# A transformer layer with eight experts on Trainium2: the copies of three weight slices move from DMA to VectorE

## What was changed

The copies leave SyncE's DMA queue. VectorE makes them with `tensor_copy`, each slice in three pieces of 2048 columns, one piece at the end of each of the steps 3 to 10 of a block (two in step 10), two blocks ahead; those for block 1 come before block 0. GpSimd issues `ahead` later: slices 0 and 1 in the steps 6 and 9 rather than 2 and 3, slice 2 in step 1 of the next block rather than step 4, and the rows of the finished block are added in step 3 instead of 1.

```diff
 (SyncE)
-                def copy(b, s):
-
-                    dst, src = (PB, PA) if b % 2 else (PA, PB)
-                    if b >= 2:
-                        y.wait_ge(S["dmm"], NS * (b - 2) + s + 1)
-                    y.wait_ge(S[f"W{src[s]}"], 16 * ((b - 1) // 2 + 1))
-                    y.dma_start(W(dst[s], 0, ROW), W(src[s], 0, ROW)).then_inc(S[f"cp{s}"], 16)
...
-                y.wait_ge(S["wmm"], 32)
-                for i in range(4):
-                    y.wait_ge(S[f"xo{i}"], 64)
-                for b in range(1, NB):
-                    for s in range(3):
-                        copy(b, s)
 (GpSimd)
                 def ahead(b, s):
 
                     place = (PB if b % 2 else PA)[s]
-                    g.wait_ge(S[f"cp{s}"], 16 * b)
+                    g.wait_ge(S[f"cp{s}"], 3 * b)
...
-                        if s == 1 and b:
+                        if s == 1 and 1 <= b < NB - 1:
+                            ahead(b + 1, 2)
+                        if s == 3 and b:
                             add_rows(b - 1)
                         if s in (4, 6, 8, 10) and s - 1 < 3 + NCS and b + 1 < NB:
                             pair(b + 1, s - 1)
-                        if s in (2, 3, 4) and b + 2 < NB:
-                            ahead(b + 2, s - 2)
+                        if s in (6, 9) and b + 2 < NB:
+                            ahead(b + 2, s // 3 - 2)
 (VectorE)
+                def copy(b, k):
+
+                    s, a = k // 3, 2048 * (k % 3)
+                    dst, src = (PB, PA) if b % 2 else (PA, PB)
+                    if b >= 2:
+                        v.wait_ge(S["dmm"], NS * (b - 2) + s + 1)
+                    v.wait_ge(S[f"W{src[s]}"], 16 * ((b - 1) // 2 + 1))
+                    if b >= 2:
+                        v.wait_ge(S[f"cp{s}"], 3 * (b - 1))
+                    v.tensor_copy(W(dst[s], a, 2048), W(src[s], a, 2048)).then_inc(S[f"cp{s}"], 1)
+
+
+                v.wait_ge(S["wmm"], 32)
+                for i in range(4):
+                    v.wait_ge(S[f"xo{i}"], 64)
+                for k in range(9):
+                    copy(1, k)
                 rows(0)
                 for n in range(NE + 3):
                     b, s = divmod(n, NS)
...
+                    if s >= 3 and b + 2 < NB:
+                        copy(b + 2, s - 3)
+                        if s == NS - 1:
+                            copy(b + 2, 8)
```

## What the kernel has to compute

```python
def _L0_ffn_ref(x, router_w, gate_proj, up_proj, down_proj):   # D = 1024, F = 2816, 8 experts
    scores = jnp.einsum('btd,de->bte', x, router_w).astype(jnp.float32)
    probs = jax.nn.softmax(scores, axis=-1)
    routing_weights, routing_idx = jax.lax.top_k(probs, 2)
    routing_weights = (routing_weights / jnp.sum(routing_weights, axis=-1, keepdims=True)).astype(x.dtype)
    ...
    gate = jnp.einsum('bted,edf->btef', dispatched, gate_proj)
    up = jnp.einsum('bted,edf->btef', dispatched, up_proj)
    acts = jax.nn.silu(gate) * up
    expert_out = jnp.einsum('btef,efd->bted', acts, down_proj)
    return jnp.einsum('bted,bte->btd', expert_out, expert_w)
```

## Where the time went without the edit

| | before |
|---|---|
| time, median of 3 | 2793.8 us (2793.62 to 2805.48) |
| profiled execution: its own time | 2788.11 us |
| span of the slowest core (core 1), the one shown | 2786.6 us |
| spans of the other cores | 2734.8 to 2785.5 us |
| mean granted TensorE clock, core 1 | 0.903 |
| PE, DVE, ACT, POOL busy | 78%, 37%, 31%, 21% |
| q0, issued by GpSimd: MB, share of 16 engines | 245.09, 48.0% |
| q1, issued by SyncE: MB, share | 263.90, 28.8% |
| of it copies W<-W | x114, 1536.0 KB each |

### Its profile

One profiled execution on the slowest core, in us unless ns is written; L12 is line 12 of the kernel. 1 busy time (PEld: TensorE's weight loads), 2 busy tenths in 40 slices (PEclk: granted clock), 3 DMA queues, 4 the chain that ended last, 5 costly groups with the idle time before them and its releaser, 6 DMA issues.

```text
span 2786.6 us, 42129 instructions; the slowest of 8 cores (2734.8 to 2786.6 us)
## 1 busy us (share of the span) xinstructions
PE 2167.3 (78%) x12823; PEld 1021.7 (37%) x12823; DVE 1043.8 (37%) x2531; ACT 859.5 (31%) x1268; POOL 572.2 (21%) x552
## 2 busy tenths in 40 slices
PE   2348877878788786653887879879879788887998
PEld 1224433334333332221443434334334343333443
DVE  3235465555646557553221212212212222122222
ACT  3335756656566674431110101101101011010111
POOL 1001000000000002322322323323323233232331
PEclk9779999999999997776998989989989899898999
DMA  8977796876959959638788895886977969698641
GB/s 193 157 156 107 111 142 114 130 106 101 140 94 142 137 99 201 182 94 186 204 227 264 231 319 173 232 258 206 280 236 198 320 189 291 215 253 267 206 160 24
DMA packets 125284, 511.68 MB, mean 184 GB/s; under 512 B 48320, under 2 KB 56128, under 8 KB 101760
## 3 DMA queue, kind: packets, MB, share of 16 engines
q0 software_dynamic: 76480, 245.09, 48.0%
q1 hardware_dynamic: 48592, 263.90, 28.8%
HBM read 1216.05 MB, written 103.72 MB: 474 GB/s over the span
## 4 chain that ended last, share of the span: by engine, by line
PE 46%; DMA 26%; DVE 11%; ACT 7%; issue 6%; POOL 1%; DVEq 0%; SPq 0%; another core or an unknown queue 0%; ACTq 0%; POOLq 0%
PE psA L844 19%; DMA W<-wf,wixf 11%; PE psS L871 9%; DMA W<-wbs,wix 7%; PE psF L632 5%; ACT pS L928 5%; DMA W<-W 3%; DMA xin<-x 3%; DVE rec L1091 3%; PE psF L651 3%; PE psA L727 3%; PE psF L766 2%; PE psS L704 2%; ACT kb L920 2%; DVE tp L1032 1%
## 5 line engine op out<-in xcount | busy, mean ns | idle before, releaser
L844 PE MATMUL psA<-W,xT 128*128 128x512 bf16 x3432 | 860.4, 396 | 190.6 <-DMA W<-wbs,wix 124.5
L928 ACT ACTIVATE pS<-psS 128x1024 bf16<-128x1024 f32 (+3 forms) x640 | 539.2, 898 | 256.7 <-PE psS L706 240.6
L1363 DVE TENSOR_TENSOR act<-tg,psA 128x256 bf16<-128x256 f32 x429 | 180.6, 421 | 1098.7 <-ACT tg L995 957.2
L844 PEld LDWEIGHTS psA<-W,xT 128*128 128x128 bf16 x3432 | 343.3, 101 | 639.1 <-issue 269.3
L995 ACT ACTIVATE tg<-psA 128x256 f32<-128x256 f32 x429 | 164.7, 384 | 1314.3 <-PE psA L844 1262.1
L871 PE MATMUL psS<-W,actT 128*128 128x512 bf16 x1716 | 456.2, 390 | 0.1
L727 PE MATMUL psA<-pS,vS 64*128 64x512 bf16 (+3 forms) x2560 | 363.4, 365 | 34.4 <-DVE ts L1084 30.2
L704 PE MATMUL psS<-qT,kT 64*128 64x512 bf16 (+3 forms) x640 | 230.3, 360 | 70.7 <-ACT pS L928 59.1
L706 PE MATMUL psS<-qT,kT 64*128 64x512 bf16 (+3 forms) x640 | 234.0, 366 | 0.0
L555 POOL DMA_INDIRECT W<-wf,wixf x114 | 114.5, 1004 | 522.3 <-DMA W<-W 399.0
L871 PEld LDWEIGHTS psS<-W,actT 128*128 128x128 bf16 x1716 | 154.1, 100 | 108.6 <-issue 12.1
(11 more groups left out here) (137 smaller groups left out, 1735.7 us busy)
## 6 DMA issues: line engine op xcount, KB each, us to landing
W<-W SPq DMA_DIRECT2D x114, 1536.0 KB
wbs<-wf POOLq DMA_DIRECT2D x42, 1536.0 KB, 32.5
cs<-cossin SPq DMA_DIRECT2D x64, 512.0 KB, 17.1
W<-wf POOLq DMA_DIRECT2D x11, 1536.0 KB
xin<-x SPq DMA_DIRECT2D x32, 512.0 KB, 19.4
xb<-x SPq DMA_DIRECT2D x16, 512.0 KB, 10.6
out<-x SPq DMA_DIRECT2D x16, 512.0 KB, 4.6
qT<-qT SPq DMA_DIRECT2D x64, 64.0 KB, 17.5
```

Source lines behind the costliest of these rows:

```text
L844: ins = p.matmul(psA[n % 2][:, :], xT[:, b % 2, dt, :], W(place, 512 * dt, 512), start=(dt == 0), stop=(dt == DT - 1))
L928: s.activation(pS[:, gu % NP, :, c0:512], psS[gu % 2][:, :].rearrange("p (a q) -> p a q", a=2)[:, :, c0:512], AF.Exp, scale=0.125).then_in ...
L1363: v.tensor_mul(act[:, n % 2, :], tg[:, n % 2, :], psA[n % 2][:, 256:512]).then_inc(S["act"], 1)
```

## A guess before measuring

TensorE was taken to bound the kernel while an expert stays, DMA when it changes. 2794 us before, minus 250 at the changes, plus 10, gave 2554; predicted 2555 us, range 2505 to 2630.

## Timing with the edit

New time over old: 0.9642, so faster.

The changed kernel took 2693.95 and 2696.11 us, 0.9642 of the time before (95% interval 0.9587 to 0.9698): 3.6% faster, about 100 us, where 239 us were forecast. Two more runs, at 2799.8 and 2816.07 us, had one die at a lower granted clock and are not compared.

The account below looks back on a forecast made before the run.

Parts of the forecast that it names:

- DMA bounds a change of expert: When the expert changes, DMA engines are full and TensorE gets through only 53 matmuls in 20 us at clock 0.81.
- a change is where the gain lies: Some 300 us hang on the seven expert changes: 188 us of waits for weights, about 115 of lower clock.
- the loads of a change take 65 to 75 us of engine time once the copies are gone: At an expert change, the loads without the copies need about 65 to 75 us of DMA engine time.
- 46 us of engine time that the copies gave back at a change: Around one change the copies take 30.4% of 150 us, 46 us, beside 81 us of everything else.
- the loads almost fit into 16 to 25 steps of 2.7 us: Between first load's issue and last slice's use, the loads almost fit; a few microseconds remain at each change.
- VectorE's pieces hide behind the matmuls: On VectorE a 2048-column piece takes at most 1.4 us, within the engine's 2.6 us idle per step.
- The feared wait in VectorE's order: Pieces waiting for loads delay TensorE's product, each block growing 3 to 5 us: about 2920 us; chance of slower 0.03.
- added 10 us for VectorE's work: The sum adds 10 us; the nine pieces ahead of block 0 were put at perhaps 5 us.
- 80 to 90% of the 300 us of waits and low clock would go: At the seven expert changes, about 250 us of the 300 us were expected to go.

Follow-up runs that it names:

- run 111: No follow-up run: "run" is a verb here; blocks between expert changes get through 111 matmuls in 20 us.

## Afterwards

### Why the direction was right and the size was wrong

**What caused the outcome.** When a core changes its expert it reads eleven new slices, and its neighbour, the other core of its pair, does so at nearly the same time. The two share the bandwidth of memory. With the copies gone, the loads could use the DMA engines all of the time, but with both cores asking, the float32 slices came in at 154 GB/s written (308 read) and the bf16 slices, which are loaded in pairs, at 333. With every other core's weight loads left out and nothing else changed, the changed kernel's loading cores wrote them at 207 and up to 429 GB/s and the kernel took 2586.61 instead of 2696.11 us. So about 100 us of the missing 141 (2555 forecast, 2696 measured) are this contention. It is the two cores of a pair that share: loads on one whole die only left that die's cores at 2671 to 2689 us; loads on one pair per die left those at 2651 to 2674; loads on one core of each pair let them end at 2574 to 2585.

The Trainium skill, HBM Reference, section Specifications (TRN2), states that the two cores of a domain share its bandwidth, with about 358 GB/s for each when both stream and about 425 for one that streams alone. This case's runs agree: while the bf16 slices were read, 312 to 359 GB/s in 10 us with both (381 once, on the pair whose changes were out of step), 425 to 429 with one. That the shared part is the memory itself is the page's statement; the runs show a limit on the bytes read, which the two cores of a pair share.

**That DMA bounds a change of expert, and that a change is where the gain lies: right.** The waits for weights fell from 188.4 to 106.5 us, and the blocks between changes still run 111 matmuls in 20 us.

**That the loads of a change take 65 to 75 us of engine time once the copies are gone: wrong, and this is the step that failed.** I read the loads' cost off the share of the engines that their queue took while the copies ran beside it, 54.2% of 150 us, and took it for a fixed amount of work. It is the time that packets took, and that grew. With the copies gone, the queue took 64.2% of a window of 150 us around a change (96 us) for nearly the same bytes, and in the whole kernel 1428 us of engine time instead of 1338, for the same 76480 packets; with the neighbours' loads left out it was 1336 us (51.7% of 2585.1). In the kernel before, whose copies between two places in SBUF still ran, leaving out the neighbours' loads changed it less: 4 to 41 us on each loading core, where it was 40 to 90 in the changed kernel. These numbers fit a reading that no run shows by itself: the copies had kept each core from asking memory for more, and with them gone the two cores of a pair hold each other up. The engines are full for 83 us at a change on the slowest core and for 77 on another; with the neighbour not loading, for 64, close to the 65 to 75 of the forecast. Of the 46 us of engine time that the copies gave back at a change, the queue took about 15 itself (96 us instead of 81).

**That the loads almost fit into 16 to 25 steps of 2.7 us: off, by its own numbers too.** The steps are 43 to 68 us, the loads were put at 65 to 75 us, so that even the forecast left a gap that it priced at a few microseconds. And the steps were too many by two or three. I counted in GpSimd's steps. GpSimd waits for the down matmuls of a step, which TensorE does two steps after its gate and up matmuls, so that TensorE is about three steps ahead when a load is issued. In the trace it was ready for the first pair 43 us after the first issue, where 19 steps of GpSimd's numbering would be 51, and the last slice came 83 us after that issue. The change also issues the loads later than the kernel before did: with the copies left out in both, the old order took 2660.28 us (0.9562 of the kernel before) and the new one 2686.72 (0.9636), so the order costs 20 to 26 us, which the forecast had at nothing.

**That VectorE's pieces hide behind the matmuls: right.** I allowed 1.4 us for a piece; it took 692 ns. The pieces left out, with the loads in the same order, gave a ratio of 0.9636 (0.9611 to 0.9662) against 0.9642 with them. The feared wait in VectorE's order did appear, 126 us in all before the pieces, but TensorE waited only 17 us for VectorE's transposed activations, and 0.5 us with the pieces left out. Several of VectorE's waits end within 0.1 us of one of TensorE's own, at 1476.1 and at 1485.5 us for instance, as both wait for loads of the same queue. The sum of the forecast added 10 us for VectorE's work while its text names only 5, for the nine pieces ahead of the first block; those are 6 us of copying at 692 ns each, and what they cost the kernel was not measured.

**That 80 to 90% of the 300 us of waits and low clock would go: wrong.** The excess of matmul time, which the lower clock after the waits brings, fell only from 115 to 97 us and the waits by 82. Every change still has several waits of 2 to 5 us, and 10 us windows with such waits show the granted clock down to 0.66. A core without loads takes 2504 to 2530 us, and one that loads while its neighbour does not 2574 to 2585. So in this order the forecast of 2555 lies below what a core takes even with no contention; those 20 to 30 us, beyond the 100 of contention, go with the waits that remain.

### What to carry to other kernels

The busy time of a DMA queue is not an amount of work (here 1338, 1428 and 1336 us for the same packets): before you take it as one, see whether the traffic you remove may have held back the rest, and hold the rate of the loads against what the core gets when its neighbour is quiet. Where both cores of a pair run the same schedule, count the bytes read, float32 sources in full, and divide by the rate with both cores reading. Count a load's deadline from the trace, from its issue to the first matmul that uses it, and not in the step numbers of the engine that issues it.

### What I had not expected

- The pair 6 and 7 was about 80 us faster than the others in the changed kernel, 2607.2 and 2596.8 us against 2668.2 to 2694.6. With no loads of their own these two cores took 2510.8 and 2521.9 us, like the rest, so it is not their work. In the one change shown they were out of step: core 6 (first fence) had its engines full at 0.99 from 1410 us, while core 7 (second) reached 1.01 only from 1440; and core 6 gained only 22 us when core 7's loads were left out, where the cores 0, 2 and 4 gained about 100.

```profile
1410.00:1420.00 10.00, 10.00 (x54) 4.80 (x53) 3.54 (x11) 1.53 (x4) 3.95 (x4) 1.00 0.99 189
```

```profile
1430.00:1440.00 10.00, 10.00 (x54) 4.81 (x53) 4.34 (x11) 1.54 (x4) 4.90 (x6) 1.00 0.67 91
1440.00:1450.00 10.00, 10.00 (x60) 5.00 (x58) 4.66 (x11) 1.54 (x4) 2.93 (x3) 1.00 1.01 161
```

  That being out of step is the reason was not tested: shifting one core of each pair on purpose wasn't tried.
- The loads of the seven changes, eleven slices and 25 MB read at each, still cost a core that reads alone 55 to 76 us in all (each even core against its neighbour, whose loads were left out), although its engines are full for only 64 us at a change. What TensorE waits for then are the slices cast from float32: 44.5 of the 55.0 us that core 0's gate and up matmuls waited.
